# Small stage ahead of a block's experts on TensorE, and sample 1's choice of experts dealt out differently

**Profile.** One profiled execution on the slowest core, in us unless ns is written; L12 is line 12 of the kernel. 1 busy time (PEld: TensorE's weight loads), 2 busy tenths in 40 slices (PEclk: granted clock), 3 DMA queues, 4 the chain that ended last, 5 costly groups with the idle time before them and its releaser, 6 DMA issues.

```text
span 651.3 us, 15021 instructions
## 1 busy us (share of the span) xinstructions
PE 635.1 (98%) x5774; PEld 404.2 (62%) x5774; DVE 535.3 (82%) x1071; ACT 555.1 (85%) x569; POOL 400.6 (62%) x389
## 2 busy tenths in 40 slices
PE   6878999999999999999999999999999999999998
PEld 4645666666666666666666666666666666655565
DVE  2868898988889899898988889898888989978444
ACT  2466989898988989988888898889898888999994
POOL 2235666666757667666666766666675666566673
PEclk9999999999999999999999999999999999999999
DMA  8787796959769495986949598694967759394940
GB/s 231 215 190 188 188 194 158 222 159 222 194 149 234 130 227 147 219 199 147 230 132 225 156 207 214 138 219 140 225 173 185 160 142 211 91 227 106 222 87 33
DMA packets 40465, 116.22 MB, mean 178 GB/s; under 512 B 6090, under 2 KB 27210, under 8 KB 36170
## 3 DMA queue, kind: packets, MB, share of 16 engines
q1 hardware_dynamic: 40010, 115.00, 74.4%
q10 hardware_dynamic: 384, 0.26, 0.2%
HBM read 100.30 MB, written 14.42 MB: 176 GB/s over the span
## 4 chain that ended last, share of the span: by engine, by line
PE 89%; DVE 3%; DMA 3%; ACT 2%; SPq 1%; issue 1%; DVEq 0%
PE psum L961 36%; PE psum L970 35%; PE psum L921 5%; PE psum L889 5%; PE psum L903 2%; PE psum L867 2%; PE psum L858 2%; ACT hid L552 2%; PE psum L880 1%; DMA hid<-in_w 1%; DVE wout L757 1%; SPq L263 1%; DMA route_scratch<-routeT 1%; PE psum L926 1%; DMA wb<-route_scratch 0%
## 5 line engine op out<-in xcount | busy, mean ns | idle before, releaser
L552 ACT ACTIVATE hid<-psum,b_s 128x1024 f32<-128x1024 f32 x512 | 530.9, 1121 | 59.7 <-PE psum L961 59.5
L457 POOL TENSOR_TENSOR total<-total,wout 128x512 f32<-128x512 f32 x190 | 247.5, 1302 | 152.5 <-DVE wout L757 138.9
L961 PE MATMUL psum<-parts,w_s 128*128 128x512 f32 x1024 | 286.3, 418 | 5.9 <-DVE wout L757 2.3
L757 DVE SCALAR_TENSOR_TENSOR wout<-psum,b_s,wb 128x256 f32<-128x256 f32 x512 | 221.0, 478 | 74.1 <-PE psum L970 70.5
L970 PE MATMUL psum<-hid,w_s 128*32 128x256 f32 x4096 | 247.6, 382 | 0.1
L961 PEld LDWEIGHTS psum<-parts,w_s 128*128 128x128 f32 x1024 | 183.5, 188 | 63.5 <-ACT hid L552 18.6
L970 PEld LDWEIGHTS psum<-hid,w_s 128*32 128x32 f32 x4096 | 120.0, 109 | 112.8 <-ACT hid L552 44.7
L452 POOL TENSOR_TENSOR total<-wout 128x512 f32<-128x512 f32 x32 | 41.2, 1289 | 42.3 <-DVE wout L757 42.3
L439 POOL TENSOR_TENSOR lo<-hT,hi 128x256 fp32r<-128x256 f32 x32 | 22.9, 735 | 24.2 <-ACT hi L520 18.8
L889 PE MATMUL psum<-ynT,wm_s 128*128 128x256 f32 x128 | 36.3, 410 | 0.4 <-ACT ynT L509 0.4
L921 PE MATMUL psum<-wo_s,mixT 128*128 128x256 f32 x120 | 33.9, 405 | 0.0
(11 more groups left out here) (65 smaller groups left out, 411.2 us busy)
## 6 DMA issues: line engine op xcount, KB each, us to landing
wb<-route_scratch SPq DMA_DIRECT2D x116, 512.0 KB, 8.8
parts<-parts_scratch SPq DMA_DIRECT2D x62, 256.0 KB, 6.2
xT<-in_xt SPq DMA_DIRECT2D x16, 256.0 KB, 12.9
pf<-in_prof SPq DMA_DIRECT2D x16, 256.0 KB, 11.5
xin<-in_x SPq DMA_DIRECT2D x16, 256.0 KB, 12.4
parts_scratch<-hi SPq DMA_DIRECT2D x31, 128.0 KB
parts_scratch<-lo SPq DMA_DIRECT2D x31, 128.0 KB
out_rows<-fin SPq DMA_DIRECT2D x15, 256.0 KB, 5.8
```

Source lines behind the costliest of these rows:

```text
L457: nc.gpsimd.tensor_tensor(total[:], total[:], wout[:, g, h * HALF:(h + 1) * HALF], ALU.add).then_inc(summed, 1)
L552: nc.scalar.activation(hid[k % 2][:, j], hidden_banks(n), ACT.Gelu, bias=b1_s[:, e:e + 1]).then_inc(gelu_done, 1)
L757: last = nc.vector.scalar_tensor_tensor(out=wout[:, g, at:at + TOK], in0=expert_bank(k, h)[:, j * TOK:(j + 1) * TOK], scalar=b2_s[:, e:e + 1],
L961: last = nc.tensor.matmul(hidden_banks(n)[:, cols], w1_s[:, e], parts[c][:, cols], start=True, stop=True)
```

**Old kernel.**

| | before |
|---|---|
| median of 3 runs | 654.03 us |
| the profiled execution's own time | 653.09 us |
| its span in the profile | 651.3 us |
| TensorE matmul busy | 635.1 us (98%) |
| VectorE busy | 535.3 us (82%) |
| ScalarE busy | 555.1 us (85%) |
| GpSimd busy | 400.6 us (62%) |
| chain of work that ended last | TensorE 89%, VectorE 3%, DMA 3%, ScalarE 2% |
| granted clock | 0.997 |

**Task.**

```python
z = relu(x @ Wd[profile] + bd[profile])            # "down"
y = x + z @ Wu[profile] + bu[profile]              # "up"
yn = (y - mean(y)) * rsqrt(var(y) + eps) * g + b   # normalise, "turn" (transpose)
t = (yn @ Wm + bm).reshape(-1, 32)                 # "heads0", "heads1"
w = softmax(t @ expert_emb)                        # "logits"
topw, topi = top_k(w, 2)                           # "choose"
hmid = gelu(einsum('td,edi->tei', t, W1) + b1)     # "hidden"
eo = einsum('tei,eio->teo', hmid, W2) + b2         # "experts"
comb = (take_along_axis(eo, topi) * topw).sum(1)   # "weight", "sum"
out = x + comb.reshape(...) @ Wo + bo              # "project0", "project1"
```

**Patch.** From block 8 on (`k >= BLOCKS`) TensorE runs the small stage between the hidden stages and the experts of block k-1, and the ring is taken in that order. VectorE drains the small stage ahead of the weighting; for "up" only the residual goes ahead, and the statistics follow the weighting. The 19 steps of sample 1's choice are spread four to a block over blocks 1 to 4 with the last three in block 5, and its route is turned and kept in block 5 and not in block 4. ScalarE's tanh of a sample runs in block 7 and not in block 4, the one after the logits. At the start the first parts are stored after the loads of samples 3 and 4, and the parts of sample 0's second half are loaded after the first route has been stored and loaded.

```diff
-FIRST_STEPS = {1: (0, 6), 2: (6, 12), 3: (12, 19), 4: (19, 19)}
+FIRST_STEPS = {1: (0, 4), 2: (4, 8), 3: (8, 12), 4: (12, 16)}
...
 def turned_in(k):
-    if k == 4:
-        return 1
     s = k // BLOCKS + 1
-    return s if k % BLOCKS == 5 and s > 1 and real(s) else None
+    return s if k % BLOCKS == 5 and real(s) else None
...
# ring_order
+        if k >= BLOCKS:
+            for key in small_stages(k):
+                small(next(uses) % 4, key)
         if k > 0:
             large(("out", k - 1))
...
-        for key in small_stages(k):
-            small(next(uses) % 4, key)
+        if k < BLOCKS:
+            for key in small_stages(k):
+                small(next(uses) % 4, key)
...
# SyncE
             place_first_parts()
-            store_first_parts()
             load_sample(3)
             load_xT(4)
             load_x(4)
-            load_parts(0, 1)
+            store_first_parts()
             store_route(0)
             load_first_wb()
+            load_parts(0, 1)
             load_wb_split(0, 1)
...
# ScalarE
-                        if j == 1 and g > 0 and stage(p, g - 1)[0] == "logits":
-                            half_angle(stage(p, g - 1)[1])
+                        if j == 1 and g == 7 and real(p + 2):
+                            half_angle(p + 2)
...
# VectorE
-                    if k > 1 and k - 1 < LAST:
+                    if 1 < k < BLOCKS:
                         weight(k - 1, 0)
                         weight(k - 1, 1)
                     if name == "up":
                         residual(s)
+                        if k >= BLOCKS:
+                            weight(k - 1, 0)
+                            weight(k - 1, 1)
                         statistics(s)
                         aggregate(s)
...
                     if name in ("project0", "project1"):
                         finish(s, int(name[-1]))
-                    if g == 5 and p > 0 and real(p + 1):
+                    if BLOCKS <= k <= LAST and name != "up":
+                        weight(k - 1, 0)
+                        weight(k - 1, 1)
+                    if k == 5:
+                        choose(1, FIRST_STEPS[4][1], CHOOSE)
+                    if g == 5 and real(p + 1):
                         keep_route(p + 1)
...
-                    if k == 4:
-                        keep_route(1)
                     if g == 7 and real(p + 3):
                         normalise(p + 3)
...
# TensorE
+                if k >= BLOCKS:
+                    for key in small_stages(k):
+                        run(*key)
                 if k > 0:
                     experts(k - 1, 0)
                     experts(k - 1, 1)
...
-                for key in small_stages(k):
-                    run(*key)
+                if k < BLOCKS:
+                    for key in small_stages(k):
+                        run(*key)
                 if turned_in(k) is not None:
                     turn_route(turned_in(k))
```

**Forecast.** The prediction took TensorE to bound the kernel where the change acts. It summed 654 + 6 (gelu hand-over) + 13.5 (turn) - 2 (start) to about 671.5 us, and predicted 671 us, range 658 to 679.

**Effect.** Run time went up by 3.8%.

The changed kernel takes 680.03 us (median of 5 runs, 677.39 to 682.77) against 655.15 us before (median of 5 runs): the ratio is 1.0383, with a 95% interval of 1.0367 to 1.0400. It is slower by some 25 us. The profiled execution took 677.39 us and its span is 675.5 us, 24.2 us above the span before.

A forecast was written before the change was run, and what follows sets the result against it.

The forecast's parts named there:

- A gain of 2 us at the start: At the kernel's start, dealing out sample 1's choice and moving the stores may take back 1 to 2 us of VectorE waits.
- TensorE has no slack in the steady part: From about 80 us on TensorE is always busy, so whatever makes it wait goes straight into the time.
- Block 0's turn waits about 1.0 us in 13 samples: Block 0's turn wants block 7's normalised sample at 269.99, ready near 270.85: TensorE waits about 1.0 us, 13 to 14 us total.
- The place in the ring that the experts take next: In the accumulator ring, experts wait for the block's second gelu: 0.05 to 0.1 us in most of some 80 blocks, about 6 us.
- The strongest way to the other side: Normalising sooner and in half of 1.60 us, free gelu hand-over, 2 us at the start: 652 us; faster by over 0.3%: 0.08.

**Why the prediction was wrong in its size and right in its two main waits.**

The change made the kernel 25 us slower (1.038 of the time before). **The main cause** is that TensorE runs the turn of a freshly normalised sample ahead of block 0's experts and so asks for it before VectorE has it: with only the turn put back behind the experts, the kernel took 664.0 us and not 680.0, 16.0 us of the 25.

The prediction said 671 us, 658 to 679, and slower with a chance of 0.87. The direction was right, the time lies 1 us above the range. Two steps failed. A gain of 2 us at the start was counted that did not come: with only the start of the change and its later tanh the kernel took 1.0013 of the time before. And the wait for the place in the ring that holds the transposed route was put at nothing; it costs 0.3 us in each of twelve samples, some 3.5 us. Another 1 us is the kernel before, taken at 654.0 us and measured at 655.2. The terms, one by one:

- *TensorE has no slack in the steady part, so every new wait goes into the time.* Right for the changed kernel. The kernel before was not quite free of ScalarE, though: with a quarter of each block's first gelu left out it took 4.0 us less. A TensorE that is shown 100% busy for 40 us can still be held back by a tenth here and there: a wait of 0.1 to 0.2 us was drawn here as a longer matmul, and the same 5774 matmuls are shown busy for 10.3 us more.
- *Block 0's turn waits about 1.0 us in 13 samples, 13 to 14 us.* Right, and the size nearly so: the idle time in the trace is 1.01 us. Its working came to 0.86 us (normalised data near 270.85, wanted at 269.99), rounded up. The normalising took 1.84 us and not the 1.60 taken over from the old order, but began 0.25 us behind the weighting and not 0.41, and ended 4.95 us after block 7's experts had started, where 4.89 was worked out. From block 7's experts to block 1's it is 10.53 us against 9.29 before, 1.24 us more, and putting the turn back gave 16.0 us. Of that some 1.8 us belong to the next term: block 1's experts wait 0.14 us for a gelu only while the turn stands ahead (with the gelu shortened and the turn left ahead the 10.53 us became 10.39). That leaves about 14 us for the turn. The choice step and the normalising stand behind the weighting in VectorE's order, and VectorE did not idle once the weighting had begun. The Trainium skill, "PSUM — Partial Sum Buffer", section "Engine vs sequencer instructions", says that VectorE's queue is strictly first in, first out; the trace agrees, as the normalising (at 277.84) began only when the weighting and one more step were done, though the deviation it needs (GpSimd's power) had been ready since 275.74, 2.1 us earlier.
- *The place in the ring that the experts take next is freed by the block's second gelu and no longer by its first: 0.05 to 0.1 us in some 80 blocks, 6 us.* Right, though the wait was a little longer. Shortening the first gelu took 10.9 us off the changed kernel and 4.0 us off the kernel before, so 6.9 us are new. In the affected blocks it is 0.11 to 0.14 us each.
- *Dealing out sample 1's choice and moving the stores takes back 1 to 2 us of waits at the start.* This step failed. With the start of the change and its later tanh alone the kernel took 655.2 us, 1.0013 of before (0.9991 to 1.0034): no gain is shown. The experts that run in block 5 did start 3.8 us earlier, but the transpose of sample 1's route, now one block later and still in TensorE's order, waited 2.56 us for VectorE's last steps of that choice. The work had been spread thinner without asking who waits for its end.
- *Left out of the sum: the route's place.* In the new order of the ring the place that holds the transposed route is taken next by block 6's third hidden stage, not its fourth, 0.5 us sooner, while VectorE copies the route only after a whole weighting. The interval of that block grew from 5.02 to 5.31 us, in twelve samples 3.5 us. Copying the route between the two halves of the weighting brought it from 5.32 to 5.13 us and gave 1.6 us in the time; a fourth stage then waited 0.3 us for the weighting, so 1.6 us is a floor.

Put together without counting block 1's wait twice, the terms are 14.2 (turn) + 6.9 (gelu hand-over) + 3.5 (route) + 0 (start) = 24.6 us, against 24.9 between the medians of the changed kernel and of before. The route's 3.5 us is an estimate from the traces' intervals, and a microsecond of such a sum is within the spread of the times. With the three waits taken out together, the kernel took 652.2 us, where the kernel before with the same columns left out took 650.9. Against the forecast's 6 + 13.5 - 2 = 17.5 us, the misses are 0.7 us on the turn, 0.9 on the hand-over, 3.5 on the route and 2 on the start.

The strongest way to the other side was that the normalising comes sooner and runs in half of its 1.60 us, and that the hand-over costs nothing. Neither happened: the normalising took 1.84 us, and the hand-over cost 6.9. The length of the normalising matters, though: the same pair of instructions took 0.74 us where GpSimd stood idle. Had it taken that here, it would have ended 1.10 us sooner, and the turn's wait of 1.01 us would be gone. This is an estimate; no run took GpSimd's sums away, so how much of the turn's wait is the new order and how much GpSimd's work beside the normalising stays open. What is shown is that the wait goes when the turn alone moves back.

**What to carry to other kernels.**

In a kernel in which one engine is full and every buffer comes from a ring, moving a stage forward gained nothing of itself here. It shortens the time that each of its inputs, and each release it hands on, has to arrive, by the length of what it overtakes: go through the moved stage, the stage overtaken, and every later holder of their places, and compare each with when its event comes. A stage may be moved ahead one by one; here putting a single one of eight back returned almost two thirds of the loss. The waits of 0.11 to 0.14 us showed among no matmul's waits here: measure from one start of the same stage to the next, and test it by shortening the suspected producer in both kernels, since the old one may hang on it too.

**What the runs showed of the hardware that was not expected.**

The same pair of normalising instructions took 0.74 us where GpSimd was idle and 1.84 us where it was summing. Timeline of the changed kernel at its start, then the sum that ran beside the later one:

```profile
38.37 0.69 POOL L429 TENSOR_TENSOR rstd<-vareps,minus_half 128x2 f32<-128x2 f32 x1
...
39.10 0.74 DVE L617 TENSOR_SCALAR yn<-y,mv,rstd 128x256 f32<-128x256 f32 x2 [1.08 <-POOL rstd L429]
...
276.81 2.72 POOL L459 TENSOR_TENSOR total<-total,wout 128x512 f32<-128x512 f32 x2 [1.07 <-DVE wout L759]
```

GpSimd's next work after the first of them began at 42.00 us, and its two sums covered 276.81 to 279.53 of the second, which ran from 277.84. The Trainium skill, "SBUF — State Buffer", section "SBUF: two separate sides", says that VectorE (in a mode that uses two ports, or with two SBUF inputs beside a GpSimd instruction that reads SBUF) and GpSimd share one pair of ports, and that one of them blocks the other for the length of an instruction. By that rule the trace agrees: the pair with GpSimd beside it took 1.1 us longer, somewhat less than one of GpSimd's sums (1.32 us on average). Taken singly, the first of the pair took 0.42 us, though the end of a sum ran beside it, and the second 1.50 us, and it ended 0.15 us after the second sum. In the kernel before, the pair at 268.83 divides into 1.28 us, again ending 0.15 us after a sum, and 0.40 us once GpSimd had stopped.

Over the whole kernel the mean normalising rose from 767 to 857 ns and VectorE's busy time from 535.3 to 561.7 us with the same 1071 instructions. A step of the choice shows the same, first in the kernel before, where a sum of GpSimd ended at 265.15, and then in the changed one, where its sums ran until 274.63:

```profile
264.99 0.44 DVE L678 SCALAR_TENSOR_TENSOR t_rest<-t_one,ldiff 128x256 f32<-128x256 f32 x1
```

```profile
273.49 1.41 DVE L680 SCALAR_TENSOR_TENSOR t_rest<-t_one,ldiff 128x256 f32<-128x256 f32 x1
```

That the rise follows from which instructions now meet is an inference; no run here took GpSimd's sums away.
